# Reordering the head of a transformer block's kernel: loads, layer norm, rotations and maximum units ahead of the first exponential

## The chip, the cores and the metric

The kernel runs on one core of one Trainium2 chip. The metric is the device time of one execution in microseconds. The core has TensorE (matmuls, PE in the rows, with its weight loads as PEld), VectorE (DVE), ScalarE (ACT), GpSimd (POOL), and SyncE (SP), which here issues every DMA.

## The reference

x has 8 batches of 1024 tokens with 256 channels, in f32. A causal attention with 16 heads of 16 channels and rotary embedding is followed by a small network that is applied three times:

```python
x = x + attn(layernorm(x), Wqkv, Wo, bo)          # q and k are rotated by cos/sin tables;
                                                  # softmax(q k^T / 4, causal) v, then @ Wo + bo
h = layernorm(x)
gf = global_net(mean of h over the tokens)
out = h
for _ in range(3):
    tf = coupling_net(out)                        # gelu layers 256 -> 256 -> 128 -> 64 -> 1
    out = out + (0.1 + adaptive_range * ((0.7 * gf + 0.3 * tf) - 0.5) * 2) * twist(out)
x = x + out
```

## The kernel before

**Frames.** Every engine runs the same double loop, `frames`: b from -2 to 8, and in each b 40 ticks (`NX`), with a function `network(b)` ahead of tick 20 (`F_AT`). A tick of batch b holds the scores, exponentials and products with V of one step of its attention, and beside them pieces of other batches: the normalisation and transposes of batch b+2 (`LATER`), the rotations, V and the maximum units of batch b+1 (`NEXT`), the output projection and the network of batch b-1 (`PAST`). Each engine's instructions stand in the order in which the ticks write them out, and semaphores tie the engines together. The frames -2 and -1 have no attention yet: all work in them is the *head*, ahead of the first exponential.

**One bank for the side work.** PSUM has eight banks: 0 to 2 hold maximum units, 3 to 5 scores, 6 the product with V, and 7 all else. `BANK7` says at which tick which piece uses bank 7: `xn` (four transposes into the normalised, transposed x), `rope` (the projection of one eighth of q or k), `v`, `turn` (transpose of a group's maxima), `wo`, `ln2`, `y`. TensorE waits until the piece before has been copied out (`bank7_free`).

**Normalisation.** VectorE makes statistics of eight blocks (`STATS`, L712) and aggregates them (L717). GpSimd makes 1/std in four small steps (`std`, L479 to L485), ScalarE applies them in eight activations (`APPLY`, L606).

**Rotations.** Eight of them make q and k of a batch; rotations 0 to 3 serve head groups 0 and 1, the others groups 2 and 3. ScalarE copies the projection (L575, three buffers `raw`); GpSimd multiplies with cos (`COS`, L505), VectorE shuffles, multiplies with sin and adds (L727, L729, L737); then the result is split into three bf16 parts: the first by ScalarE (`PART0`, L598), the remainder by GpSimd (`REM`, L497), the second by ScalarE (`PART1`, L602), the third by GpSimd (`PART2`, L492). SyncE stores the parts (L383). There are two buffers of parts, and the first part of rotation u waits until the store of rotation u-2 has landed:

```python
                    if 4 * b + u // 2 > 0:
                        act.wait_ge(p_st[u % 2], STORED * (4 * b + u // 2))
```

`rope_unit(t, after)` gives the rotation whose piece stands at tick t; the seven pieces follow the projection by 1, 1, 3, 4, 5, 6 and 7 ticks. In `BANK7` rotations 0 to 3 are three ticks apart.

**Stacks and units.** `load_stack` (`STACKS`) waits for the stores of a half's four rotations and loads, for one head group, the parts of k and q as stacked rows (KS, QS). KS also has three rows of ones, filled once by GpSimd (L547). A *maximum unit* is one product of a block of QS with KS on TensorE (`max_unit`, L861) and the row maximum on VectorE, masked (L755) or plain (L759); three banks take them in turn. A group has 48, a batch 192 units. When a group's 48 are done (L764), its maxima are transposed (`turn_maxima`), negated by ScalarE (L590), split by GpSimd (L511 to L517) and put by SyncE into three more rows of QS (`shift`, L397): scores then come out with the row's maximum taken off. A group's scores wait for that. `units_at(b, t)` says how many units a tick has: in the head 72, spread evenly over ticks 20 to 39 of frame -1, and the other 120 of batch 0 evenly over its ticks 0 to 26.

**Start.** SyncE issues 11 loads of weights and tables, and x of batch 0 after them. TensorE, VectorE, ScalarE and GpSimd wait for all 11 and for all constants, V's fill with ones (L464) among them, before their first frame. The first activation loads ScalarE's table.

Of the kernel before, what the change touches and what calls it, by code (L numbers as in the profile page):

```python
# [13 lines left out]
P = 128  # L14
# [73 lines left out]
PREP = [(kind, k) for kinds in (("xn",), ("rope", "v")) for _, (kind, _, k) in sorted(BANK7.items()) if kind in kinds]  # L88
# [5 lines left out]
def rope_unit(t, after):  # L94

    return next((k for k, at in ROPE_AT.items() if at + after == t), None)

# [30 lines left out]
N_0 = 72  # L128
T_0 = 27
# [6 lines left out]
def units_at(b, t):  # L136

    if b == -1:
        return share(N_0, NX - F_AT, t - F_AT) if t >= F_AT else 0
    if b == 0:  # L140
        return share(AB - N_0, T_0, t) if t < T_0 else share(N_L, NX - T_0, t - T_0)
# [16 lines left out]

STACKS = [(17, NEXT, 0), (20, NEXT, 1), (0, NOW, 2), (3, NOW, 3)]
# [5 lines left out]
BO = {37: range(3), 38: range(3, 5), 39: range(5, 8)}  # L165

# [23 lines left out]
def program(nc, x, wqkv, wo, bo, w1, w2, w3, gw1, gw2, cols, cos_t, sin_t, out):  # L190
    x_v = x.rearrange("b (t p) c -> b p t c", p=P)
    out_v = out.rearrange("b (t p) c -> b p t c", p=P)
    with ExitStack() as ctx:
# [68 lines left out]
        w_ld = sem("w_ld")  # L262
        consts = sem("consts")
        k_ones = sem("k_ones")
# [65 lines left out]
        def prep_at(b, kind, k):  # L330
            return len(PREP) * b + PREP.index((kind, k)) + 1

# [18 lines left out]
        def _(sp):  # L351
            for dst, src in ((wqkv_s, wqkv), (wo_s, wo), (w1_s, w1), (w2_s, w2), (gw1_s, gw1)):
                sp.dma_start(dst[:], src.rearrange("(t p) n -> p t n", p=P)).then_inc(w_ld, 16)
            for dst, src in ((w3_s, w3), (gw2_s, gw2), (col, cols), (bo_s, bo),
                             (cos_s, cos_t), (sin_s, sin_t)):
                sp.dma_start(dst[:], src).then_inc(w_ld, 16)

# [69 lines left out]
            def tick(b, t):  # L427
# [8 lines left out]
                u = rope_unit(t, PART2)  # L436
                if u is not None and live(b + NEXT):
                    store_parts(b + NEXT, u)
                for first, whose, g in STACKS:
# [7 lines left out]
            def network(b):  # L447
# [3 lines left out]
                if live(b + LATER):  # L451
                    load_x(b + LATER)

            frames(tick, network)
# [3 lines left out]
        def _(pool):  # L458
# [5 lines left out]
            g.memset(V[:], 1.0).then_inc(consts, 1)  # L464
            g.memset(sgn[:], 1.0).then_inc(consts, 1)
            pool.wait_ge(consts, 6)
# [6 lines left out]
            pool.wait_ge(consts, 9)  # L473
            pool.wait_ge(w_ld, 16 * 11)
# [13 lines left out]
            def rope(b, t):  # L488
                u = rope_unit(t, PART2)
# [4 lines left out]
                u = rope_unit(t, REM)  # L494
# [4 lines left out]
                u = rope_unit(t, COS)  # L499
                if u is not None:  # L500
                    c = rope_tile(u)[2]
                    pool.wait_ge(prep_ev, prep_at(b, "rope", u))
# [25 lines left out]
            def tick(b, t):  # L528
# [5 lines left out]
                if live(b) and t in BO:  # L534
                    pool.wait_ge(r_ld, 16 * (b + 1))
# [5 lines left out]
                if live(b + LATER) and t == RSTD:  # L541
# [3 lines left out]
                if b == -1 and t == F_AT - 1:  # L545
                    pool.wait_ge(rp_p2, 4)
# [10 lines left out]
        def _(act):  # L557
            a = nc.scalar

            def from_bank7(b, t):  # L560
                kind, batch, k = bank7_at(b, t)
                bank = ps[:, 7, :]
# [13 lines left out]
                elif kind == "v":  # L576
                    a.activation(V[:, batch % 2, 2 * k:2 * k + 2, :, 0:D],
# [7 lines left out]
                elif kind == "turn":  # L585
                    negate(batch, k)

            def negate(b, g):
                act.wait_ge(m_T, NG * b + g + 1)
                a.activation(shf[:, 0], ps[0:HG * TB, 7, 0:P], ACT.Copy, scale=-1.0).then_inc(m_cp, 1)  # L590

            def split(b, t):
                u = rope_unit(t, PART0)
# [5 lines left out]
                u = rope_unit(t, PART1)  # L599
# [9 lines left out]
            def norms(b, t):  # L609
# [4 lines left out]
                if live(b + LATER):  # L614
                    for q in APPLY.get(t, ()):
# [504 lines left out]
```

## Time and profile before

| | us |
|---|---|
| median of 3 runs | 1774.26 |
| lowest, highest | 1772.52, 1778.79 |
| the profiled execution | 1783.64 |
| its span in the trace | 1781.9 |
| busy in the span: PE, DVE, ACT, POOL | 1569.5, 1227.4, 1091.3, 590.4 |

The profile is of one execution. Busy times are sums over the span of each engine's instructions; they say nothing yet of which engine sets the end in a stretch. Times within the trace are microseconds from the span's start.

### The profile page before, as it was taken

Reading aid. Unit: us, or ns where it says so; the run is one execution under the profiler, and the core shown is the slowest. Engines: PE = TensorE matmul, PEld = TensorE weight load, DVE = VectorE, ACT = ScalarE, POOL = GpSimd, SP = SyncE. Lnnn points to the kernel's source line nnn. Section 1 sums busy time; section 2 is a strip of 40 time slices with the busy share of each in tenths; the row PEclk is TensorE's granted clock in tenths of the full one; section 3 lists DMA queues with packets and bytes.
Section 4 is the critical chain, followed back from the end, with each engine's and each line's share of the span. In section 5 each row is a group of like instructions: output and inputs, shape, how many; then the busy total and the mean of one; then the engine's idle time right before and its main releaser. Section 6 shows DMA issues by size and latency. Waiting matters only on the chain.

```text
span 1781.9 us, 25471 instructions
## 1 busy us (share of the span) xinstructions
PE 1569.5 (88%) x8384; PEld 664.7 (37%) x8384; DVE 1227.4 (69%) x3444; ACT 1091.3 (61%) x2167; POOL 590.4 (33%) x878
## 2 busy tenths in 40 slices
PE   3479798999989998999999998999999998899876
PEld 1223333443334433443344433443334432343242
DVE  1488687777877688767877688767877678666123
ACT  2226566765767467665767567675767566665733
POOL 2633344511444025420444026420554016210300
PEclk9769989999999999999999999999999999999978
DMA  2513624340354204550344304550344204400300
GB/s 87 165 59 103 174 63 125 114 128 1 127 130 127 72 13 149 152 143 1 121 121 132 83 2 149 137 167 1 116 114 133 70 1 151 126 13 1 109 13 24
DMA packets 106100, 165.70 MB, mean 93 GB/s; under 512 B 11120, under 2 KB 88048, under 8 KB 99824
## 3 DMA queue, kind: packets, MB, share of 16 engines
q1 hardware_dynamic: 105968, 164.07, 31.3%
q8 instruction: 67, 1.10, 0.3%
q14 instruction: 65, 0.53, 0.1%
HBM read 87.23 MB, written 76.02 MB: 92 GB/s over the span
## 4 chain that ended last, share of the span: by engine, by line
PE 60%; ACT 12%; DVE 10%; POOL 7%; issue 5%; DMA 5%; SPq 1%; ACTq 0%; POOLq 0%; DVEq 0%
PE ps L861 58%; ACT prob L632 5%; DVE ps L755 3%; DVE mx L759 2%; DMA rec<-recip_dram 2%; POOL prob L525 2%; POOL raw L497 2%; ACT prob L685 2%; DMA xn<-in_x 1%; POOL res L537 1%; ACT xn L606 1%; POOL rot L505 1%; DVE swp L727 1%; DVE swp L729 1%; POOL parts L492 1%
## 5 line engine op out<-in xcount | busy, mean ns | idle before, releaser
L632 ACT ACTIVATE prob<-ps 128x512 f32<-128x512 f32 (+1 forms) x1280 | 641.9, 559 | 184.4 <-PE ps L861 179.0
L755 DVE CUSTOM_DVE_ANT_0 ps<-ps,mask 128x128 f32<-128x128 f32 (+3 forms) x1024 | 479.1, 516 | 248.2 <-PE ps L861 245.9
L861 PE MATMUL ps<-KS,QS 96*128 96x512 bf16 (+3 forms) x1536 | 458.1, 338 | 60.6 <-DMA QS<-q_stack_dram 20.8
L525 POOL TENSOR_SCALAR_AFFINE_SELECT prob<-prob 128x256 f32<-128x256 f32 (+1 forms) x384 | 193.2, 508 | 884.5 <-ACT prob L632 884.3
L861 PE MATMUL ps<-QS,KS 99*128 99x512 bf16 (+3 forms) x1536 | 427.2, 334 | 53.9 <-ACT prob L632 41.2
L759 DVE TENSOR_REDUCE mx<-ps 128x1 f32<-128x512 f32 x512 | 324.0, 682 | 84.8 <-PE ps L861 83.1
L861 PE MATMUL ps<-prob,V 128*32 128x512 f32 (+3 forms) x3072 | 321.9, 507 | 25.4 <-ACT osb L624 17.6
L861 PEld LDWEIGHTS ps<-KS,QS 96*128 96x128 bf16 x1536 | 144.8, 99 | 424.4 <-issue 103.5
L861 PEld LDWEIGHTS ps<-QS,KS 99*128 99x128 bf16 x1536 | 141.2, 99 | 232.8 <-ACT prob L632 142.2
L861 PE MATMUL ps<-oT,w_s 128*128 128x512 f32 x384 | 187.1, 610 | 0.0
L861 PE MATMUL ps<-prob,w_s 64*128 64x256 f32 (+2 forms) x576 | 166.4, 483 | 14.4 <-ACT prob L685 9.0
L861 PE MATMUL ps<-xnT,wqkv_s 128*128 128x512 f32 x256 | 132.3, 641 | 4.5 <-ACT raw L575 2.8
L682 ACT ACTIVATE prob<-ps,col 128x512 f32<-128x512 f32 x96 | 65.9, 686 | 92.7 <-PE ps L861 92.7
L861 PEld LDWEIGHTS ps<-prob,V 128*32 128x32 f32 x3072 | 67.5, 108 | 130.8 <-issue 65.0
L505 POOL TENSOR_TENSOR rot<-raw,cos_s 128x512 f32<-128x512 f32 x64 | 88.1, 1376 | 74.0 <-ACT raw L575 73.9
L861 PEld LDWEIGHTS ps<-prob,w_s 64*128 64x128 f32 (+2 forms) x576 | 58.1, 169 | 107.7 <-ACT prob L682 36.8
L861 PEld LDWEIGHTS ps<-oT,w_s 128*128 128x128 f32 x384 | 67.8, 191 | 62.5 <-issue 61.9
L575 ACT ACTIVATE raw<-ps 128x512 f32<-128x512 f32 x64 | 38.2, 597 | 83.3 <-PE ps L861 83.3
L492 POOL TENSOR_TENSOR parts<-raw,parts 128x512 bf16<-128x512 f32 x64 | 74.3, 1162 | 37.3 <-ACT parts L602 37.3
L602 ACT ACTIVATE parts<-raw 128x512 bf16<-128x512 f32 x64 | 40.3, 630 | 67.3 <-POOL raw L497 67.3
L839 DVE TENSOR_TENSOR rec<-raw,oT 128x512 f32<-128x512 f32 x48 | 33.2, 692 | 67.2 <-ACT raw L696 67.2
L497 POOL TENSOR_TENSOR raw<-rot,parts 128x512 f32<-128x512 f32 x64 | 78.5, 1226 | 0.0
(86 smaller groups left out, 1562.1 us busy)
## 6 DMA issues: line engine op xcount, KB each, us to landing
KS<-k_stack_dram SPq DMA_DIRECT2D x32, 768.0 KB, 6.2
QS<-q_stack_dram SPq DMA_DIRECT2D x32, 768.0 KB, 9.3
q_stack_dram<-parts SPq DMA_DIRECT2D x32, 384.0 KB, 2.6
k_stack_dram<-parts SPq DMA_DIRECT2D x32, 384.0 KB, 2.6
heads_dram<-osb SPq DMA_DIRECT2D x24, 512.0 KB, 3.4
xn<-in_x SPq DMA_DIRECT2D x8, 1024.0 KB, 7.1
q_stack_dram<-parts SPq DMA_DIRECT2D x32, 256.0 KB, 3.0
k_stack_dram<-parts SPq DMA_DIRECT2D x32, 256.0 KB, 2.9
```

The lines of the kernel that those rows point to most:

```text
L492: g.tensor_tensor(parts[:, u % 2, 2], raw[:, (8 * b + u) % 3], parts[:, u % 2, 1], ALU.subtract).then_inc(rp_p2, 1)
L497: g.tensor_tensor(raw[:, (8 * b + u) % 3], rot[:, u % 2], parts[:, u % 2, 0], ALU.subtract)\
L505: g.tensor_tensor(rot[:, u % 2], raw[:, (8 * b + u) % 3], cos_s[:, c * CW:(c + 1) * CW], ALU.mult).then_inc(rp_cos, 1)
L525: g.affine_select(out=block_in, in_=block_in, compare_op=ALU.is_ge, fill=0.0, base=0, pattern=[[0, 2], [0, n], [1, P]], channel_multiplier ...
L575: a.activation(raw[:, n % 3], bank, ACT.Copy).then_inc(prep_ev, 1)
L602: a.activation(parts[:, u % 2, 1], raw[:, (8 * b + u) % 3], ACT.Copy).then_inc(rp_p1, 1)
L632: a.activation(prob[:, buffer(b, step, pair), h % 2, 0:w], ps[:, s_bank(n), 0:w], ACT.Exp, scale=float(D) ** -0.5).then_inc(s_free, 1)
L682: a.activation(h1[:, c, half], ps[:, 3 + 2 * c + half, :], ACT.Gelu, bias=col[:, B1 + half:B1 + half + 1]).then_inc(f_act, 1)
L685: a.activation(h2[:, c], ps[:, 3 + 2 * c, :], ACT.Gelu, bias=col[:, B2:B2 + 1])\
L755: v.tensor_tensor_reduce(out=bank, in0=bank, in1=mask[:, off:off + w], scale=1.0, scalar=NEG, op0=ALU.add, op1=ALU.max, accum_out=dst).the ...
L759: v.tensor_reduce(out=dst, in_=bank, axis=AX.X, op=ALU.max)\
L861: return t_.matmul(dst, lhsT, rhs, start=first, stop=last)
```

## The change

It redoes the frames -2 and -1 and the spread of batch 0's units.

- x is loaded first, then Wqkv, then the tables of cos and sin, each with a semaphore of its own; the other weights follow, and are waited for where they are first used. V's fill comes behind the other constants and is waited for by the first copy into V. ScalarE makes a one-column exponential first.
- In these two frames the side work takes banks 3 to 7 in turn (`bank_at`); the first score waits until they are free.
- All eight rotations of batch 0 stand two ticks apart (ticks 0 to 14 of frame -1), then the four pieces of V (15 to 18).
- Both stacks of the first half are asked for at tick 14. The fill of KS's ones moves from tick 19 of frame -1 to frame -2, behind the first `std`.
- 48 units stand in ticks 20 to 25, eight to a tick, and their turn at tick 26; 14 more units follow, one to a tick. Batch 1's statistics stand at ticks 26 to 28, its activations at 30 to 33, its transposes at 34 to 37.
- x of batch 1 is loaded at `network(-1)`, as before; by SyncE's order this now comes behind the stores of seven rotations.
- Batch 0 makes the other 130 units: five a tick in ticks 0 to 21, four a tick in ticks 22 to 26.

```diff
+BANK7_M1 = {2 * k: ("rope", NEXT, k) for k in range(8)} | {15 + k: ("v", NEXT, k) for k in range(4)}
+BANK7_M1 |= {26: ("turn", NEXT, 0)} | {34 + k: ("xn", LATER, k) for k in range(4)}
...
-    kind, whose, k = (BANK7_0 if b == 0 else BANK7).get(t, (None, 0, 0))
+    kind, whose, k = {-1: BANK7_M1, 0: BANK7_0}.get(b, BANK7).get(t, (None, 0, 0))
...
+EARLY = [(b, t) for b in (-2, -1) for t in range(NX) if bank7_at(b, t)[0]]
+
+
+def bank_at(b, t):
+    return 3 + EARLY.index((b, t)) % 5 if b < 0 else 7
...
+ROPE_AT_0 = {k: t for t, (kind, _, k) in BANK7_M1.items() if kind == "rope"}
...
-N_0 = 72
-T_0 = 27
+
+UNITS_M1 = [0] * F_AT + [8] * 6 + [1] * 14
+UNITS_0 = [5] * 7 + [5] * 15 + [4] * 5
...
+STACKS_M1 = [(14, NEXT, 0), (14, NEXT, 1)]
 STACKS = [(17, NEXT, 0), (20, NEXT, 1), (0, NOW, 2), (3, NOW, 3)]
...
+STATS_M1, AGGR_M1, RSTD_M1 = {26: range(3), 27: range(3, 6), 28: range(6, 8)}, 28, 29
+APPLY_M1 = {30: range(2), 31: range(2, 4), 32: range(4, 6), 33: range(6, 8)}
...
+            load_x(0)
+            sp.dma_start(wqkv_s[:], wqkv.rearrange("(t p) n -> p t n", p=P)).then_inc(qkv_ld, 16)
+            for dst, src in ((cos_s, cos_t), (sin_s, sin_t)):
+                sp.dma_start(dst[:], src).then_inc(rot_ld, 16)
+            for dst, src in ((wo_s, wo), (w1_s, w1), (w2_s, w2), (gw1_s, gw1)):
+                sp.dma_start(dst[:], src.rearrange("(t p) n -> p t n", p=P)).then_inc(w_ld, 16)
+            for dst, src in ((w3_s, w3), (gw2_s, gw2), (col, cols), (bo_s, bo)):
+                sp.dma_start(dst[:], src).then_inc(w_ld, 16)
...
-            g.memset(V[:], 1.0).then_inc(consts, 1)
             g.memset(sgn[:], 1.0).then_inc(consts, 1)
...
-            pool.wait_ge(consts, 9)
-            pool.wait_ge(w_ld, 16 * 11)
+            g.memset(V[:], 1.0).then_inc(v_ones, 1)
+            pool.wait_ge(consts, 8)
...
-                if b == -1 and t == F_AT - 1:
-                    pool.wait_ge(rp_p2, 4)
+                if b == -2 and t == RSTD:
+                    pool.wait_ge(n1_rs, 4)
                     g.memset(KS[ROWS:ROWS_S], 1.0).then_inc(k_ones, 1)
...
-            act.wait_ge(w_ld, 16 * 11)
-            act.wait_ge(wbc, 4)
-            act.wait_ge(consts, 9)
+            act.wait_ge(consts, 8)
+            a.activation(table[:, 1:2], power[:, 0:1], ACT.Exp)
...
                 if n == 1:
                     pe.wait_ge(k_ones, 1)
+                    for bank in range(3, 7):
+                        bank7_free(bank)
```

The small products of weight columns on VectorE move to `network(-1)`.

## Rows read from the trace of the kernel before

**Rows 1.** Windows: length, busy PE, PEld, DVE, ACT, POOL, then PEclk, DMA, GB/s.

```profile
0.00:134.40 134.40, 69.54 (x171) 29.94 (x172) 65.42 (x188) 30.13 (x55) 58.61 (x50) 0.81 0.34 105
134.40:205.00 70.60, 66.79 (x408) 26.17 (x412) 56.73 (x172) 49.08 (x99) 28.05 (x40) 0.98 0.44 125
...
211.00:215.00 4.00, 3.89 (x10) 2.03 (x11) 1.38 (x2) 2.39 (x4) 0.44 (x2) 0.53 1.00 295
```

**Rows 2.** Chain of waits, batch 0's first twenty ticks, shares by line.

```profile
by line: PE ps L861 66.9%; DVE ps L755 8.7%; DVE mx L759 8.3%; DVE swp L729 5.4%; DVE swp L727 3.2%; ACT prob L632 2.7%; issue 1.2%; POOL prob L525 0.9%; DVE rot L737 0.8%; ACT osb L624 0.7%; DVE mx L755 0.5%; DVE mt L755 0.5%; ACTq L631 0.
```

**Rows 3.** Timeline, start to first rotation: start, us, instruction, idle before.

```profile
1.29 0.45 SPq L353 DMA_DIRECT2D wo_s<-in_wo  x1
...
1.68 6.93 POOL L464 MEMSET V<- 128x8192 f32 x1
...
6.20 0.43 SPq L361 DMA_DIRECT2D xn<-in_x  x1
...
14.61 2.71 DVE L712 BATCH_NORM_STATS2 stats<-xn 128x6 f32<-128x256 f32 x8 [2.33 <-DMA xn<-in_x]
17.35 0.64 DVE L717 BATCH_NORM_AGGREGATE mv<-stats 128x2 f32<-128x6 f32 x8
...
20.94 1.28 ACT L606 ACT_TABLE_LOAD   x1 [20.94 <-POOL shift_n L485]
22.23 4.04 ACT L606 ACTIVATE xn<-xn,shift_n,rstd 128x256 f32<-128x256 f32 x8
...
31.56 0.60 ACT L566 ACTIVATE xnT<-ps 128x512 f32<-128x512 f32 x1 [1.21 <-PE ps L883]
...
36.03 0.60 ACT L575 ACTIVATE raw<-ps 128x512 f32<-128x512 f32 x1 [3.87 <-PE ps L861]
```

**Rows 4.** Timeline, rotations of batch 0.

```profile
47.96 0.74 DVE L727 STREAM_SHUFFLE swp<-raw 128x512 f32<-128x512 f32 x1
...
48.53 1.26 POOL L505 TENSOR_TENSOR rot<-raw,cos_s 128x512 f32<-128x512 f32 x1
...
48.73 1.61 DVE L729 TENSOR_TENSOR swp<-swp,sin_s 128x512 f32<-128x512 f32 x1
...
49.76 1.60 POOL L497 TENSOR_TENSOR raw<-rot,parts 128x512 f32<-128x512 f32 x1
50.38 1.52 DVE L737 TENSOR_TENSOR rot<-rot,swp 128x512 f32<-128x512 f32 x1
...
52.10 1.16 POOL L492 TENSOR_TENSOR parts<-raw,parts 128x512 bf16<-128x512 f32 x1 [0.74 <-ACT parts L602]
...
57.07 0.63 ACT L598 ACTIVATE parts<-rot 128x512 bf16<-128x512 f32 x1 [0.36 <-DMA q_stack_dram<-parts]
```

**Rows 5.** Timeline: ones rows of KS, first stack, first unit.

```profile
61.00 13.75 POOL L547 MEMSET KS<- 3x16384 bf16 x1
...
64.78 0.65 SPq L391 DMA_DIRECT2D KS<-k_stack_dram  x1
...
73.57 0.39 PE L861 MATMUL ps<-KS,QS 96*128 96x128 bf16 x2 [16.34 <-DMA QS<-q_stack_dram]
```

**Rows 6.** Timeline: first group's maxima, its shift, the first exponential.

```profile
120.46 0.57 DVE L764 TENSOR_TENSOR mt<-mx 128x16 f32<-128x16 f32 x1
...
126.02 1.83 SPq L397 DMA_DIRECT2D QS<-shp  x3
...
134.39 2.39 ACT L632 ACTIVATE prob<-ps 128x512 f32<-128x512 f32 x4 [2.12 <-PE ps L861]
```

**Rows 7.** DMA issues of the first 20 us: KB, us to landing.

```profile
wo_s<-in_wo SPq DMA_DIRECT2D x1, 256.0 KB, 4.6
```

**Rows 8.** The page's costliest groups: the maximum units.

```profile
L755 DVE CUSTOM_DVE_ANT_0 ps<-ps,mask 128x128 f32<-128x128 f32 (+3 forms) x1024 | 479.1, 516 | 248.2 <-PE ps L861 245.9
L861 PE MATMUL ps<-KS,QS 96*128 96x512 bf16 (+3 forms) x1536 | 458.1, 338 | 60.6 <-DMA QS<-q_stack_dram 20.8
...
L759 DVE TENSOR_REDUCE mx<-ps 128x1 f32<-128x512 f32 x512 | 324.0, 682 | 84.8 <-PE ps L861 83.1
```

More of the change, by code:

```diff
@@ L435, in tick @@
                     shift(*turned)
-                u = rope_unit(t, PART2)
+                u = rope_unit(b + NEXT, t, PART2)
                 if u is not None and live(b + NEXT):
                     store_parts(b + NEXT, u)
-                for first, whose, g in STACKS:
+                for first, whose, g in STACKS if b >= 0 else STACKS_M1:
                     if t == first and live(b + whose):
@@ L540, in tick @@
                     std(2 * (b + PAST) + c, 1, slice(4 * c, 4 * c + 4), n2_mv, n2_rs)
-                if live(b + LATER) and t == RSTD:
+                if live(b + LATER) and t == (RSTD_M1 if b == -1 else RSTD):
                     std(b + LATER, 0, slice(0, TB), n1_mv, n1_rs)
@@ L561, in from_bank7 @@
                 kind, batch, k = bank7_at(b, t)
-                bank = ps[:, 7, :]
+                bank = ps[:, bank_at(b, t), :] if kind else None
                 if kind in ("xn", "rope", "v"):
@@ L576, in from_bank7 @@
                 elif kind == "v":
+                    if batch == 0 and k == 0:
+                        act.wait_ge(v_ones, 1)
                     a.activation(V[:, batch % 2, 2 * k:2 * k + 2, :, 0:D],
@@ L614, in norms @@
                 if live(b + LATER):
-                    for q in APPLY.get(t, ()):
+                    for q in (APPLY_M1 if b == -1 else APPLY).get(t, ()):
                         apply(b + LATER + 1, 0, xn, q, n1_rs, n1)
@@ L725, in rotate @@
                         dve.wait_ge(rp_rot, 8 * b + u)
+                    if b == 0 and u == 0:
+                        dve.wait_ge(rot_ld, 32)
                     dve.wait_ge(prep_ev, prep_at(b, "rope", u))
@@ L857, in _, with bank7_free @@
             made = 0
-            bank7 = {}
+            bank7 = {bank: {} for bank in range(3, 8)}
             def mm(dst, lhsT, rhs, first, last):
                 return t_.matmul(dst, lhsT, rhs, start=first, stop=last)
-            def bank7_free():
-                for name, value in bank7.items():
+            def bank7_free(bank=7):
+                for name, value in bank7[bank].items():
                     pe.wait_ge({"prep_ev": prep_ev, "m_cp": m_cp, "x2": x2, "t2_ev": t2_ev, "y_add": y_add,
@@ L867, in bank7_free @@
                                value)
-                bank7.clear()
+                bank7[bank].clear()
             def into_bank7(b, t):
                 kind, batch, k = bank7_at(b, t)
-                bank = ps[:, 7, :]
-                if kind == "turn":
-                    turn_maxima(batch, k)
-                    return
                 if kind is None:
                     return
-                bank7_free()
+                at = bank_at(b, t)
+                bank = ps[:, at, :]
+                if kind == "turn":
+                    turn_maxima(batch, k, at)
+                    return
+                bank7_free(at)
                 if kind == "xn":
@@ L886, in into_bank7 @@
                     which, tile, c = rope_tile(k)
+                    if batch == 0 and k == 0:
+                        pe.wait_ge(qkv_ld, 16)
                     pe.wait_ge(prep_ev, prep_at(batch, "xn", 2 * c + 1))
@@ L897, in into_bank7 @@
                 elif kind == "wo":
+                    if batch == 0 and k == 0:
+                        pe.wait_ge(w_ld, 16 * 8)
+                        pe.wait_ge(wbc, 4)
                     pe.wait_ge(o_nrm, 3 * batch + 2 + k // 2)
```

104 lines of the change are left out of this document (57 added, 47 removed).

## The prediction

> **What bounds the kernel now.** I read the view by windows first, cut at the first exponential. Before it lie 134.4 us in which TensorE is busy 69.5 us and VectorE 65.4; in the 70.6 us behind it, batch 0's first twenty ticks, TensorE is busy 66.8 us at a granted clock of 0.98 [rows 1]. So the kernel has a head that no engine bounds, and a body that TensorE nearly fills. The chain of work in that body names TensorE for 67% and VectorE's lines for about 27% [rows 2]. The change touches the head and the spread of the maximum units over batch 0; batches 1 to 7 keep their order. So the gain is that by which the first exponential comes earlier, less what batch 0 pays for units it now has to make itself.
>
> The timeline of the head, in order of time: x is the twelfth transfer issued, at 6.20, and VectorE's statistics start at 14.61; the aggregate ends at 17.99, ScalarE can load its table at 20.94 and starts the eight normalising activations at 22.23; each transpose group waits for the one bank (idle 1.21 for a copy of 0.60); the first rotation's copy is at 36.03 [rows 3]. Then come rotations, where one GpSimd step takes 1.26, 1.60 or 1.16 us, and VectorE's multiply and add 1.61 and 1.52 [rows 4]. The first stack is asked for at 64.78, and the first unit runs at 73.57, having waited for it [rows 5]. Last come the 72 units with all else in between: the first group's maxima at 120.46, the first exponential at 134.39 [rows 6].
>
> **The change, step by step** (times of the new head from the span's start).
>
> *x first.* x takes the first issue, which I put at about 0.8, a first issue's place. The nearest row for 1 MB from an empty queue is Wo, issued second: with it 1 MB had been moved, and it landed 4.6 us after an issue at about 1.3 [rows 3, 7]. So x is in at about 5.9; the far bound is x's own 8.4 from issue (6.20 to 14.61) [rows 3], 9.2. Moving V's fill of 6.93 us on GpSimd behind the constants costs nothing while it ends before the aggregate does: it would start at 1.68, as now [rows 3], plus about 1 for the constants that go ahead of it, and end at 2.7 + 6.93 = 9.6, against 5.9 + 2.71 + 0.64 + 0.05 = 9.3. GpSimd's first step may be 0.3 late.
>
> *Normalising.* From statistics to ScalarE's start took 20.94 - 14.61 = 6.33; the table load (1.28) now lies ahead of it, under the load of x [rows 3]. So ScalarE starts at about 12.3 and GpSimd is free then as well.
>
> *The ones rows of KS.* This memset of 13.75 us [rows 5] moves from behind rotation 3 to here: GpSimd is taken from 12.2 to 26.0. Queued behind it is rotation 0's cosine product. From the first normalising activation to the first rotation copy the old order took 36.03 - 22.23 = 13.8, so the copy would be there at 26.1 at the latest, and some microseconds sooner with five banks. The memset is therefore what ends last: the five banks give nothing here that it doesn't take back.
>
> *Rotations.* Cosine 0 ends at 27.3. Then VectorE does add 0, shuffle 1, multiply 1, add 1 (1.52 + 0.74 + 1.61 + 1.52 = 5.4; 3.0 if each took the shuffle's 0.74), because ScalarE's order puts the first part of rotation u+1 ahead of the second part of rotation u. With two ScalarE parts (0.63 each), GpSimd's 1.16 and hand-offs, the third part of rotation 0 ends at 27.3 + 5.4 + 2.5 = 35 (32.7 at the low bound). From there a new wait sets the pace. There are two buffers of parts, so the first part of rotation u+2 waits until the store of rotation u has landed; and with rotations two ticks apart, that first part stands *ahead* of the second part of rotation u+1 on ScalarE. With three ticks between them it stood behind it. The row for it: a third part began at 52.10 and ended at 53.26, and the first part that waited for its store began at 57.07, its last 0.36 idle on that transfer: 3.8 us. One turn of the loop is 3.8 + 0.63 (first part) + 0.63 + 0.1 + 1.16 (second part, third part) = 6.3 us [rows 4]. In the old head the third parts of two rotations in a row were 4.7 us apart by the same steps (one rotation's cosine, remainder and third part, 4.0, with a hand-off of 0.7). The four rotations that the stacks need end at 35 + 3 x 6.3 = 53.9, and are stored at 57.7. Without the landing in the loop GpSimd's 1.26 + 1.60 + 1.16 = 4.0 would set it, and the stacks would start 6.9 sooner.
>
> *Stacks and units.* From the first load issue to the first unit took 73.57 - 64.78 = 8.8 [rows 5], with the same two transfers in front; x of batch 1 is no longer between them, so it may be 1.4 less. I take 8.8: first unit at 66.5. The 48 units now run with nothing between them. VectorE is what they wait for: 32 masked ones at 479.1/1024 = 0.47 and 16 plain ones at 324.0/512 = 0.63, 25.1 us, against TensorE's 458.1/1536 = 0.30 each [rows 8]. With the first product and the last maximum (0.57 [rows 6]) the group is ready at 66.5 + 0.3 + 25.1 + 0.6 = 92.5.
>
> *The tail ahead of the first exponential.* Two chains start there. The turn: from maxima to the end of the shift's issues took 127.85 - 121.03 = 6.8 [rows 6], some 2 more to land: ready by about 102. The other is batch 1's normalisation, now entirely behind the 48 units: statistics and aggregate 2.71 + 0.64 with three units between, 4.1; aggregate to ScalarE 20.94 - 17.99 = 2.95; eight activations 4.04; then the last two transpose groups and the last copy, 1.2 + 0.3 + 0.6 [rows 3], and a score of 0.4 to 0.6: 13.8. TensorE reaches the first score behind these transposes, so this one ends last: first exponential at 92.5 + 13.8 = 106.3. That is 134.4 - 106.3 = 28.1 sooner.
>
> *Given back in batch 0.* 62 units instead of 72 lie ahead, and the new spread puts 100 instead of 88 into the first twenty ticks, 12 more. Where TensorE is the chain one costs 0.30, where VectorE is, 0.52 (25.1/48): 12 x (0.67 x 0.30 + 0.27 x 0.52) = 4.1 [rows 2, 8]; nothing if gaps take them all, 6.3 if VectorE sets every tick. And TensorE now comes to the first score out of a pause. Where the old kernel restarts after one, at 211, the granted clock is 0.53 (the lower level, 1.2 GHz) for 4 us with TensorE busy 3.89 of it [rows 1]: 1.9 lost. The Trainium skill's "TensorE: Matmul & The Clock Gate" ("Loop structure matters more than you think") says that long waits between matmuls leave TensorE running cold. By that rule a closely packed head that ends in a wait restarts slow; without it this term would be nothing and the sum 1.9 better. The row at 211 agrees.
>
> **Sum.** 28.1 - 4.1 - 1.9 = 22.1 us. The profiled execution took 1783.64 (span 1781.9 and 1.7 around it), so it would take 1761.5. It stands 9.4 over the median of the runs shown, 1774.26; the gain taken from the median gives 1752.
>
> Best bounds: 2.3 from rotation 0, 1.4 from the stack, 1.1 from units back to back, 1.3 from the tail, and nothing given back: 28.1 + 6.1 = 34. Worst: x 3.3 later, the loop 0.9 longer three times, the stack 3 later, 6.3 for the units, twice the cold restart: 28.1 - 9 - 6.3 - 3.8 = 9.
>
> **The rivals.**
> - *The stores don't pace the rotations*, because they land within the GpSimd work of the next one. For it: the idle time seen on such a store is only 0.36 [rows 4]. Against: only because the old order had other work ahead of it. 6.9 more: 1745. Chance 0.12.
> - *Batch 0 takes half of it back.* The group whose scores start at tick 10 now has its last unit in tick 6, one tick ahead of its turn; if VectorE, busy 56.7 of 70.6 [rows 1], lags, TensorE waits in order at that turn. VectorE then sets every tick (6.3), and one 6.8 us turn chain is exposed once: 28.1 - 6.3 - 6.8 - 1.9 = 13: 1761. Chance 0.20.
> - *The change doesn't carry through*: batch 0 gives back all but 5 us. That needs a wait in batch 0 for something fixed in time, and the late stacks of groups 2 and 3 are the only one: stored by about 85, they are loaded well before tick 7. 1771. Chance 0.05.
> - *Slower*: the stores, on the same queue as all loads, land late. The place is the wait of a first part for its buffer; the price is three landings. It decides once a landing takes 3.8 + 22.1/3 = 11.2 us; at 14 each the time is 1752 + 3 x 10.2 = 1783. Loads of a stack needed 8.8 under traffic [rows 5], but after the first loads nothing else is on the queue. Chance 0.04.
>
> **Chances.** The sum as worked out 0.59, the four rivals 0.12, 0.20, 0.05, 0.04. A measurement of this kernel can tell about 0.3%, 5.3 us. Faster: 0.59 + 0.12 + 0.20 = 0.91, less 0.02 for batch 0 taking more than rival two says: 0.89; the same 0.07; slower 0.04. The range goes from the best bound of the sum, 1740, to just past rival two, 1764; what it leaves out is the last two rivals and the far ends.
>
> **What would show it.** Right: statistics at about 6; the 13.75 us memset from about 12 to 26 with GpSimd's first product right behind it; third parts 6.3 apart, ScalarE idle on the stores ahead of each first part; first unit near 66; VectorE solid for 25 us; maxima at about 92; first exponential near 106; the clock about 0.5 there. Batch 0's first twenty ticks take about 76 us instead of 70.6. Wrong: rotations 4 us apart (rival one), a TensorE wait at tick 7 (rival two), a first exponential past 130 (slower).

## The result and the profile after

The changed kernel takes 1753.87 us (median of 4 runs, 1749.76 to 1762.2), the kernel before 1776.53 (4 runs): ratio 0.9881, 95% interval 0.9848 to 0.9913. 1752 was forecast. Faster by more than 0.3%, as forecast with 0.89. The profiled execution took 1757.38, span 1755.6, 26.3 less than before; by the medians it is 22.7, since the profiled execution of the kernel before (1783.64) lies 7.1 over its median and that of the changed kernel 3.5.

The first view is that by windows: one stretch ahead of the first exponential, one of the length that [rows 1] has behind it, and the restart that answers to the one at 211.

```profile
0.00:108.40 108.40, 64.18 (x161) 29.27 (x162) 60.36 (x174) 29.91 (x56) 58.12 (x50) 0.70 0.54 157
108.40:179.00 70.60, 66.29 (x397) 25.12 (x396) 59.57 (x181) 48.68 (x97) 27.68 (x39) 1.00 0.27 82
...
188.00:192.00 4.00, 4.00 (x11) 2.22 (x10) 1.38 (x2) 2.39 (x4) 0.84 (x2) 0.50 0.98 295
```

The head is 26.0 us shorter: the first exponential comes at 108.38 instead of 134.39 [rows 6]. In the stretch behind it TensorE is nearly as busy as before, at a granted clock of 1.00 instead of 0.98, and VectorE has 59.6 us of work in it instead of 56.7: the units that moved there.

The timeline of the start, against [rows 3] (start, us, instruction, idle before):

```profile
0.79 0.46 SPq L384 DMA_DIRECT2D xn<-in_x  x1
...
2.65 6.92 POOL L503 MEMSET V<- 128x8192 f32 x1
...
6.60 2.71 DVE L750 BATCH_NORM_STATS2 stats<-xn 128x6 f32<-128x256 f32 x8 [6.60 <-DMA xn<-in_x]
...
12.84 4.04 ACT L642 ACTIVATE xn<-xn,shift_n,rstd 128x256 f32<-128x256 f32 x8 [9.89 <-POOL shift_n L515]
12.86 13.75 POOL L581 MEMSET KS<- 3x16384 bf16 x1
...
20.14 0.60 ACT L609 ACTIVATE raw<-ps 128x512 f32<-128x512 f32 x1 [1.25 <-PE ps L904]
...
21.64 0.69 DVE L769 TENSOR_TENSOR swp<-swp,sin_s 128x512 f32<-128x512 f32 x1
...
26.69 2.49 POOL L537 TENSOR_TENSOR rot<-raw,cos_s 128x512 f32<-128x512 f32 x2
```

x lands 5.8 us after its issue, and statistics start 8.0 sooner. ScalarE starts normalising at 12.84, with no table load ahead of it. GpSimd goes straight from the normalisation into the fill of ones, until 26.61. The first rotation's copy is there at 20.74, and GpSimd's first product waits another 6 us for GpSimd itself.

The rotations, against [rows 4]: GpSimd's third parts, and a first part on ScalarE.

```profile
35.10 1.24 POOL L522 TENSOR_TENSOR parts<-raw,parts 128x512 bf16<-128x512 f32 x1 [1.81 <-ACT parts L638]
...
40.19 0.63 ACT L634 ACTIVATE parts<-rot 128x512 bf16<-128x512 f32 x1 [3.15 <-DMA q_stack_dram<-parts]
...
41.42 1.15 POOL L522 TENSOR_TENSOR parts<-raw,parts 128x512 bf16<-128x512 f32 x1 [1.67 <-ACT parts L638]
...
46.39 0.63 ACT L634 ACTIVATE parts<-rot 128x512 bf16<-128x512 f32 x1 [3.13 <-DVE rot L777]
...
47.62 1.15 POOL L522 TENSOR_TENSOR parts<-raw,parts 128x512 bf16<-128x512 f32 x1 [2.53 <-ACT parts L638]
...
53.82 1.15 POOL L522 TENSOR_TENSOR parts<-raw,parts 128x512 bf16<-128x512 f32 x1 [2.53 <-ACT parts L638]
```

The third parts start 6.2 us apart, and the first part between the first two waited 3.15 us for the store of rotation 0. The next one waited 3.13, and the profile names VectorE there, whose add for the next rotation happened to end just then. By the program this first part needs the add before that one, which had ended at 40.54, so what it waited for is the store of rotation 1: it starts 3.82 after the end of rotation 1's third part, and the one at 40.19 started 3.85 after the end of rotation 0's. GpSimd and VectorE have gaps in each turn.

From the stacks to the first exponential, against [rows 5, 6]:

```profile
58.81 0.65 SPq L414 DMA_DIRECT2D KS<-k_stack_dram  x1
...
67.63 0.50 PE L904 MATMUL ps<-KS,QS 96*128 96x128 bf16 x3 [8.26 <-DMA QS<-q_stack_dram]
...
77.24 0.63 ACT L634 ACTIVATE parts<-rot 128x512 bf16<-128x512 f32 x1 [14.85 <-DMA q_stack_dram<-parts]
...
87.49 0.67 SPq L384 DMA_DIRECT2D xn<-in_x  x1
...
92.19 0.17 DVE L804 TENSOR_TENSOR mt<-mx 128x16 f32<-128x16 f32 x1
...
94.45 1.08 DVE L750 BATCH_NORM_STATS2 stats<-xn 128x6 f32<-128x256 f32 x3 [2.08 <-DMA xn<-in_x]
...
94.89 1.83 SPq L420 DMA_DIRECT2D QS<-shp  x3
```

```profile
101.01 4.04 ACT L642 ACTIVATE xn<-xn,shift_n,rstd 128x256 f32<-128x256 f32 x8 [7.83 <-POOL shift_n L515]
...
107.97 0.38 PE L904 MATMUL ps<-QS,KS 99*128 99x512 bf16 x1 [0.21 <-ACT xnT L600]
...
108.38 2.21 ACT L668 ACTIVATE prob<-ps 128x512 f32<-128x512 f32 x4 [0.62 <-PE ps L904]
```

The first unit comes 8.8 us after the first load. The 48 units take 24.4 us; in the old head the same group took from 73.57 to 120.46. This is the largest part of the gain: the first unit comes 5.9 us sooner, the time from it to the group's maxima is 24.6 instead of 46.9, and the time from the maxima to the first exponential 2.3 longer, 26.0 in all. It is read from the two traces; no run puts the old spread of these units back. At 77.24 a first part has waited 14.85 us: its store went into the queue behind the four stack loads. That pushes x of batch 1, whose issue stands behind the stores of seven rotations, to 87.49, and the statistics wait 2.08 us for it. The shift's last issue ends at 96.72. TensorE reaches the first score only at 107.97, behind the last transposes and their copy: batch 1's normalisation is the chain there.

### The profile page after: what moved, and what is told of

Its sections match the earlier page's. It is cut to its first block, busy times and chain, and to the rows that moved or that the text cites. A ratio compares the mean times of both kernels' runs of the same rounds, so it can differ in the third digit from the quotient of the medians.

```text
span 1755.6 us, 25475 instructions
## 1 busy us (share of the span) xinstructions
PE 1560.3 (89%) x8384; PEld 662.3 (38%) x8384; DVE 1228.4 (70%) x3444; ACT 1090.5 (62%) x2168; POOL 589.2 (34%) x878
## 4 chain that ended last, share of the span: by engine, by line
PE 58%; ACT 13%; DVE 10%; POOL 8%; issue 6%; DMA 5%; SPq 1%; ACTq 0%; POOLq 0%; DVEq 0%
PE ps L904 56%; ACT prob L668 6%; DVE ps L795 3%; DVE mx L799 2%; POOL prob L557 2%; ACT prob L724 2%; POOL res L571 1%; POOL raw L527 1%; DMA rec<-recip_dram 1%; DMA q_stack_dram<-parts 1%; DMA xn<-in_x 1%; POOL rot L537 1%; ACT xn L642 1%; DVE swp L767 1%; POOL parts L522 1%
## 5 line engine op out<-in xcount | busy, mean ns | idle before, releaser
L904 PE MATMUL ps<-xnT,wqkv_s 128*128 128x512 f32 x256 | 121.9, 602 | 0.9 <-ACT raw L609 0.5
L904 PE MATMUL ps<-wqkv_s,xnT 128*128 128x256 f32 x256 | 76.5, 452 | 11.8 <-ACT raw L609 11.8
L638 ACT ACTIVATE parts<-raw 128x512 bf16<-128x512 f32 x64 | 40.2, 628 | 59.7 <-POOL raw L527 59.6
```

The lines of the kernel that those rows point to most:

```text
L638: a.activation(parts[:, u % 2, 1], raw[:, (8 * b + u) % 3], ACT.Copy).then_inc(rp_p1, 1)
L904: return t_.matmul(dst, lhsT, rhs, start=first, stop=last)
```

## The experiments

All are edits of the changed kernel. Times of the head are from each run's own trace; "tick 19" is the time from the first exponential to the fourth copy of the attention output, which stands in tick 19 of batch 0. Each ratio is to the kernel before on the same chip.

| run | first exponential | tick 19 | median | ratio, 95% interval |
|---|---|---|---|---|
| before | 134.39 | 71.2 | 1776.53 | 1 |
| the change | 108.38 | 73.7 | 1753.87 | 0.9881 [0.9848, 0.9913] |
| x last | 116.64 | 73.7 | 1759.31 | 0.9932 [0.9908, 0.9957] |
| one bank | 125.08 | 73.7 | 1771.61 | 0.9988 [0.9971, 1.0004] |
| second part first | 100.89 | 72.5 | 1747.41 | 0.9844 [0.9816, 0.9873] |
| normalisation early | 99.74 | 72.3 | 1744.56 | 0.9829 [0.9795, 0.9864] |
| ones late | 111.55 | 72.3 | 1756.17 | 0.9884 [0.9848, 0.9920] |
| ones late, columns early | 103.72 | 73.8 | 1746.13 | 0.9848 [0.9820, 0.9876] |
| 72 units | 109.41 | 68.5 | 1750.64 | 0.9871 [0.9847, 0.9895] |
| 72 units, even | 109.70 | 69.3 | 1749.82 | 0.9867 [0.9844, 0.9890] |
| the same, stacks late | 109.72 | 69.4 | 1746.53 | 0.9836 [0.9813, 0.9859] |
| the same, VectorE behind | 116.54 | 71.9 | 1759.33 | 0.9915 [0.9900, 0.9931] |
| four together | 88.18 | 74.6 | 1735.16 | 0.9781 [0.9757, 0.9804] |
| four together, 72 units | 93.23 | 68.5 | 1734.64 | 0.9774 [0.9751, 0.9797] |

The intervals are some 0.3% wide to either side, so a step of a few microseconds is read from the traces' heads, where the same code repeats to about 0.4 us up to the maxima, and not from the medians. Behind the first exponential it repeats less well: the eight runs with the changed kernel's own spread of units, the change among them, take 72.3 to 74.6 to tick 19.

**x last.** What loading x first is worth.

```diff
-            load_x(0)
             sp.dma_start(wqkv_s[:], wqkv.rearrange("(t p) n -> p t n", p=P)).then_inc(qkv_ld, 16)
...
+            load_x(0)
             frames(tick, network)
```

> Only x's place among the loads changes: last of the twelve instead of first. Theory (the whole head hangs on x, one for one): statistics at about 14.6 instead of 6.6, and maxima and first exponential later by the same 8 us, at 116; about 8 us slower in all. Rival (the fill of ones, the stores or the stack loads have slack that takes it in): first exponential later by less than 4 us.

Statistics at 14.42, the fill of ones at 20.68, the first unit 8 us later, the first exponential 8.3 later at 116.64; 5 us in the medians, 9 by the ratios. The head hangs on x one for one.

**One bank.** What the five banks are worth.

```diff
 def bank_at(b, t):
-    return 3 + EARLY.index((b, t)) % 5 if b < 0 else 7
+    return 7
```

> Only the banks change: all side work of the head goes through bank 7 again, in the new order. The prediction's sentence (the five banks give nothing that the fill of ones doesn't take back): first exponential within 2 us of 108.4. Rival (the banks are needed further on: with one bank TensorE's V pieces wait for ScalarE's copies, which stand behind first parts that wait for stores queued behind the stack loads, and TensorE comes to the units only behind its last V piece): rotations unchanged within 2 us, but the first unit at 84 to 88 instead of 67.6, first exponential at 123 to 128 and about 16 us slower in all.

The rotations hardly move: the first third part starts at 34.22, even sooner. But the first exponential comes 16.7 us later, and the whole kernel is as slow as before within its interval. (By the traces its tick 19 still comes 6.8 us sooner than before; the one trace of the kernel before is of an execution over its median, so the medians decide.) The timeline shows where, at the pieces of V:

```profile
76.25 0.58 ACT L613 ACTIVATE V<-ps 128x512 f32<-128x512 f32 x1
...
76.88 3.71 PE L904 MATMUL ps<-wqkv_s,xnT 128*128 128x256 f32 x8 [7.37 <-ACT V L613]
...
83.11 0.33 PE L904 MATMUL ps<-KS,QS 96*128 96x128 bf16 x3
```

TensorE idles 7.37 us until ScalarE has copied the second piece of V out of the one bank, at 76.25; that copy stands behind a first part that waits for the store queued behind the stack loads. TensorE's order puts the units behind the last piece, so they start at 83.11 instead of 67.63. The prediction's "the five banks give nothing here" holds for the rotations alone; without them nearly all of the gain is gone. The banks are what lets TensorE run ahead of ScalarE to the units.

**Second part first.** The store's landing out of the loop.

```diff
+                def first():
                     u = rope_unit(b, t, PART0)
...
+                def second():
                     u = rope_unit(b, t, PART1)
...
+                for part in (second, first) if b == 0 else (first, second):
+                    part()
```

> Only ScalarE's order within a tick changes for batch 0's rotations: the second part of rotation u ahead of the first part of rotation u+1. Theory (the store's landing sits in the loop because the waiting first part stands ahead of the second part): the landing is then shared by two rotations, 3.8 + 0.6 + 1.2 + 1.3 + 1.2 = 8.1 us for two, so third parts come 4 us apart on average instead of 6.2 and the first also 1 to 2 us sooner; the first unit at about 60 instead of 67.6 and the first exponential at 100 to 102 instead of 108.4. Rival (GpSimd and VectorE, slowing each other, set the pace by themselves, or the copies into raw do): still about 6 us apart, first exponential at 107 to 109.

```profile
33.12 1.60 POOL L522 TENSOR_TENSOR parts<-raw,parts 128x512 bf16<-128x512 f32 x1
...
37.92 1.60 POOL L522 TENSOR_TENSOR parts<-raw,parts 128x512 bf16<-128x512 f32 x1
...
47.42 1.15 POOL L522 TENSOR_TENSOR parts<-raw,parts 128x512 bf16<-128x512 f32 x1
```

Third parts start 4.8 us apart instead of 6.2, the first one 2 us sooner, and the first exponential comes at 100.89, 7.5 sooner, as expected. The pace fell short of the 4 us that were expected, and the first unit came at 62.30 instead of about 60: ScalarE still waits 1.6 for single stores. GpSimd's three steps back to back would be 4.0 [rows 4]; what makes up the rest of the 4.8 was not taken apart.

**Normalisation early.** What the tail of the head is worth.

```diff
-STATS_M1, AGGR_M1, RSTD_M1 = {26: range(3), 27: range(3, 6), 28: range(6, 8)}, 28, 29
-APPLY_M1 = {30: range(2), 31: range(2, 4), 32: range(4, 6), 33: range(6, 8)}
+STATS_M1, AGGR_M1, RSTD_M1 = {9: range(3), 11: range(3, 6), 13: range(6, 8)}, 15, 16
+APPLY_M1 = {17: range(8)}
...
+                if b == -1 and t == 0:
+                    sp.wait_ge(prep_mm, 4)
+                    load_x(1)
```

> Only batch 1's normalisation moves: its x is asked for at tick 0 of frame -1, behind the last transpose of batch 0, its statistics stand at ticks 9, 11 and 13, the aggregate at 15, GpSimd's steps at 16 and the eight activations at 17, all ahead of the 48 units; its transposes stay where they are. Theory (from the 48th unit to the first exponential the normalisation of batch 1 is the chain, 16 us, with 2.1 us of waiting for its x): the turn is then what ends last, with its shift landing about 6.5 us behind the maxima; first exponential at 99 to 101 instead of 108.4, maxima still at about 92. Rival (the turn and the 14 units take as long anyway, or the early statistics delay the rotations by as much): first exponential at 106 or later.

```profile
91.92 0.18 DVE L807 TENSOR_TENSOR mt<-mx 128x16 f32<-128x16 f32 x1
...
99.33 0.38 PE L907 MATMUL ps<-QS,KS 99*128 99x512 bf16 x1 [0.17 <-ACT xnT L603]
...
99.74 2.17 ACT L671 ACTIVATE prob<-ps 128x512 f32<-128x512 f32 x4 [0.62 <-PE ps L907]
```

Maxima at 91.92, almost as before, and the first exponential 7.6 us behind them instead of 16.0. The statistics in the rotations cost nothing there (third parts 6.2 apart, the fourth at 53.67). Of the single steps that were added to the change, this is the largest.

**Ones late.** What the fill of ones costs in its new place. It is moved behind rotation 7's cosine.

```diff
-                if b == -2 and t == RSTD:
-                    pool.wait_ge(n1_rs, 4)
+                if b == -1 and t == 16:
+                    pool.wait_ge(rp_cos, 8)
                     g.memset(KS[ROWS:ROWS_S], 1.0).then_inc(k_ones, 1)
```

> Only the fill of KS's three rows of ones moves: from behind the first normalisation on GpSimd to tick 16 of frame -1, behind the cosine product of rotation 7, where GpSimd waits for a store. In the changed kernel GpSimd's first product follows the fill at 26.69 us although its input is there at 20.74. Theory (the fill is what ends last ahead of the rotations): the first product starts at about 20.8 and everything behind it, the first exponential too, comes 5 to 6 us sooner, at 102 to 103 instead of 108.4; the third parts stay 6.2 us apart. Rival (the stores pace the head and swallow it, or the fill in its new place delays rotation 5 and with it the load of batch 1's x): the first exponential stays within 2 us of 108.4.

Neither came. The rotations start at 21.43 and the first unit at 63.18, 4.4 sooner, as the theory has it; but the maxima come at 97.14, 5 us later, and the first exponential at 111.55. The timeline between:

```profile
58.99 13.75 POOL L581 MEMSET KS<- 3x16384 bf16 x1
...
60.12 12.70 DVE L844 TENSOR_SCALAR w_s<-den,col 128x128 f32<-128x128 f32 x1
60.31 12.56 DVE L845 TENSOR_SCALAR gw_s<-den,col 64x128 f32<-64x128 f32 x1
...
63.18 0.50 PE L904 MATMUL ps<-KS,QS 96*128 96x128 bf16 x3 [8.47 <-DMA QS<-q_stack_dram]
...
72.92 0.28 DVE L795 CUSTOM_DVE_ANT_0 ps<-ps,mask 128x128 f32<-128x128 f32 x1
```

Two of VectorE's small products of weight columns (L844, L845; 0.28 and 0.27 us in the changed kernel) last 12.70 and 12.56 us and end with GpSimd's fill, at 72.8. All units stand behind them on VectorE: the first three products of units are done at 63.7, the first maximum starts at 72.92. A new theory followed: such a product cannot run beside the fill, a unit can.

**Ones late, columns early.** The same, with those products moved to tick 39 of frame -2.

```diff
+                if b == -2 and t == NX - 1:
+                    columns()
...
-                if b == -1:
-                    columns()
```

> The run with the late fill of ones, and in it only VectorE's four small products of weight columns move: from behind rotation 7 to behind the first aggregate, where GpSimd runs nothing long. In the run with the late fill two of them took 12.7 us and ended with GpSimd's fill, and all 48 units waited behind them on VectorE. Theory (such a product on VectorE cannot run while GpSimd's fill does; the units can): units start at about 63 and run through, maxima at 87 to 88, first exponential at 103 to 104. Rival (VectorE's units are held by the fill as well): maxima at 97 as in that run, first exponential at 111.

```profile
14.32 0.29 DVE L846 TENSOR_SCALAR w_s<-den,col 128x128 f32<-128x128 f32 x1 [4.51 <-DMA bo_s<-in_bo]
14.53 0.27 DVE L847 TENSOR_SCALAR gw_s<-den,col 64x128 f32<-64x128 f32 x1
```

```profile
58.99 13.75 POOL L581 MEMSET KS<- 3x16384 bf16 x1
...
63.37 0.30 DVE L795 CUSTOM_DVE_ANT_0 ps<-ps,mask 128x128 f32<-128x128 f32 x1 [3.17 <-PE ps L904]
```

The two products take 0.29 and 0.27 again, and the units run under the fill, the first masked maximum in its usual 0.30. First exponential at 103.72: the fill of ones costs the changed kernel 4.7 us, and is better placed late if VectorE's products are out of its way.

**72 units.** Ten more units ahead of the first exponential.

```diff
-UNITS_M1 = [0] * F_AT + [8] * 6 + [1] * 14
-UNITS_0 = [5] * 7 + [5] * 15 + [4] * 5
+UNITS_M1 = [0] * F_AT + [8] * 6 + [2] * 10 + [1] * 4
+UNITS_0 = [5] * 7 + [4] * 15 + [5] * 5
```

> Only the spread of the maximum units changes: 72 instead of 62 ahead of the first exponential (24 instead of 14 behind the turn, two to a tick in ticks 26 to 35), and 120 in batch 0 at 5, 4 and 5 a tick, so 95 instead of 100 in its first twenty ticks. Theory (VectorE and TensorE wait for batch 1's normalisation there, so that the ten fit into it, and each unit in batch 0 costs about 0.2 to 0.35): first exponential at 108 to 110, the stretch from it to the score of tick 20 shorter than 79.9 by 1 to 2. Rival (the ten are paid in full ahead of the first exponential): 6 us later there, 114, and slower in all by about 4.

First exponential 1.0 later, tick 19 5.2 us sooner behind it (so is the first exponential of tick 20, where 1 to 2 were expected): five units fewer there, and another kind of them at first, since the ten that moved are 512 wide. The ten fit almost free into the wait for batch 1's normalisation.

**72 units, even.** The unit counts that the kernel before has in ticks 0 to 26 of batch 0, tick by tick, in the new kernel.

```diff
-UNITS_0 = [5] * 7 + [4] * 15 + [5] * 5
+UNITS_0 = [(i + 1) * 120 // 27 - i * 120 // 27 for i in range(27)]
```

> The run with 72 units ahead, with the other 120 spread evenly over ticks 0 to 26 of batch 0 as in the kernel before (88 instead of 95 in the first twenty ticks). From the first exponential to the fourth copy of the attention output (tick 19) the kernel before takes 71.2 us with this spread, the changed kernel 73.7 with its own, the run with 72 units 68.5. Theory (the spread over the ticks sets that stretch): 71 us again, so that the even spread costs 2.6 of it against 5, 4 and 5. Rival (what made the stretch of before slower was VectorE still being behind at the first exponential, or its late stacks): 67 to 68.5 us.

69.3 us to tick 19, between the two: the spread explains 0.8 of it, and neither theory fits whole. Cut at the copies of the output, the first and the third stretch take 16.2 and 26.1 us in the kernel before and 16.0 and 26.1 in this run. Nearly all of the difference lies in the middle one; by windows, first the kernel before, then this run:

```profile
150.60:179.50 28.90, 26.37 (x143) 9.55 (x142) 23.96 (x62) 18.30 (x39) 12.26 (x19) 0.94 0.14 45
```

```profile
125.70:153.00 27.30, 24.76 (x143) 9.15 (x142) 23.80 (x62) 18.11 (x39) 12.28 (x19) 1.00 0.15 47
```

28.9 us at a granted clock of 0.94 against 27.3 at 1.00, with TensorE's work the same (143 matmuls). A mean of 0.94 between the two levels loses 0.06 x 28.9 = 1.7 us of work, which is the difference. This is not a mark of the old order: the run of four together below, whose batch 0 is the changed kernel's, shows the same clock in the same stretch, where the changed kernel takes 27.5 us at 1.00.

```profile
106.50:135.30 28.80, 26.29 (x146) 10.02 (x146) 23.29 (x73) 18.11 (x38) 12.72 (x19) 0.94 0.14 46
```

**The same, stacks late; the same, VectorE behind.** Two causes that could have made that stretch slower before.

```diff
+                        if b == 0 and g == 2:
+                            sp.wait_ge(s_mm, HG)
```

> The run with 72 units and the even spread, in which only the loads of the stacks of groups 2 and 3 wait for the scores of tick 0, as late as in the kernel before (1.4 us behind its first exponential). That run takes 69.3 us from the first exponential to the copy at tick 19 and 235.8 to frame 1's network, the kernel before 71.2 and 241.2 with the same units at the same ticks. Theory (the late stacks, or their traffic, cost the kernel before this): 71 and 240 to 241. Rival (they don't): 69.3 and 236 within 1.

69.4, each copy within 0.1 of the run without the wait: the stacks were early enough before. (By frame 1's network the two runs differ by 2.8, 238.6 and 235.8, but only in ticks 28 to 35, with the same code; that far behind the head such a difference tells nothing.)

```diff
-UNITS_M1 = [0] * F_AT + [8] * 6 + [2] * 10 + [1] * 4
+UNITS_M1 = [0] * F_AT + [8] * 6 + [0] * 10 + [6] * 4
```

> The run with 72 units and the even spread, in which only the 24 units behind the turn move to ticks 36 to 39, so that VectorE comes to the first exponential still behind, as in the kernel before, where its reductions of the head end 3 us past it. Theory (that lag is what the first stretch of the kernel before pays): 71 us to the copy at tick 19 and 240 to 241 to frame 1's network, with the first exponential itself some 5 us later. Rival (it isn't): 69.3 and 236 within 1.

71.9 us, and the 2.6 more lie ahead of the first copy (18.6 instead of 16.0). By windows, first the run with 72 units and the even spread, then this one:

```profile
109.70:125.70 16.00, 15.98 (x94) 7.19 (x92) 12.94 (x40) 11.70 (x24) 6.46 (x9) 1.00 0.02 6
```

```profile
116.50:135.10 18.60, 18.58 (x94) 8.22 (x92) 12.95 (x40) 11.93 (x24) 6.48 (x9) 0.85 0.00 1
```

TensorE is busy throughout in both, with the same 94 matmuls; the granted clock is 0.85 instead of 1.00. It stayed at the lower level until 122 us, 5.5 behind the first exponential. So the 2.6 are a slow clock and not VectorE's lag, and the theory is not borne out: the kernel before had that lag too (its reductions run on without a gap until 2.9 us past the first exponential, here 2.0), at a clock of 1.00, and lost nothing there (16.2).

**Four together**: the edits of ones late, columns early, second part first and normalisation early, with one wait more, since GpSimd's fill now follows batch 1's normalisation.

```diff
                 if b == -1 and t == 16:
                     pool.wait_ge(rp_cos, 8)
+                    pool.wait_ge(n1_rs, 8)
```

> Four changes together: the fill of ones late, the products of weight columns early, the second part ahead of the first on ScalarE for batch 0's rotations, and batch 1's x and normalisation ahead of the units. Theory (each takes out a wait of its own in one row of waits, so they add): first unit at 57 to 59, maxima at about 82, first exponential at 89 to 92, and 1740 less some 10 us in the median, a ratio of 0.975 or less to the kernel before. Rival (without the fill and the landing, GpSimd's and VectorE's rotations pace the head and part of the four is not paid twice): first exponential at 95 or later.

```profile
80.09 0.17 DVE L814 TENSOR_TENSOR mt<-mx 128x16 f32<-128x16 f32 x1
...
88.18 2.17 ACT L678 ACTIVATE prob<-ps 128x512 f32<-128x512 f32 x4 [0.62 <-PE ps L914]
```

1735.16 us, ratio 0.9781: the first exponential 20.2 us sooner than in the changed kernel, just below the 89 to 92 that were expected, and the median 18.7; the ratio stayed short of the 0.975 that was expected. Alone the steps gave 4.7, 7.5 and 8.6, together 20.8: they lie in a row and add.

**Four together, 72 units.** The two lines of the run with 72 units, on top of the four.

> The four changes together, and 72 units ahead of the first exponential as in the run on units alone (120 in batch 0 at 5, 4 and 5 a tick). There the first exponential came 1.0 us later and the frame 1 network 4.2 sooner, because the ten units fitted into the wait for batch 1's normalisation. Here that wait is gone. Theory (the ten, all 512 wide, now cost VectorE 6 us behind the turn, of which some 5 show, and give back 5 in batch 0): first exponential at 91 to 94 instead of 88.2, the time as in the run of the four together within 3 us. Rival (a unit costs more in batch 0 than ahead of it anywhere): faster by 3 us or more, the frame 1 network at 329 or sooner instead of 332.3.

1734.64, the same within what can be told. The ten units now cost 5.05 ahead of the first exponential and give back 6.1 to tick 19. Frame 1's network starts at 329.5, close to the 329 of the rival, but the medians decide: with the wait for the normalisation gone, no difference can be told between the two places.

## Why the prediction was right

The sum came out within 2 us of the median, and within 4.2 by the profiled execution's own time (26.3 instead of 22.1). Of these 26.3, 23.5 are there at tick 19 (26.0 less 2.5); the other 2.8 come behind it and were not explained. Step by step:

- *x first*: in at 6.5 instead of 5.9; GpSimd's first step at 10.17, as the later x allows (V's fill had ended at 9.57). Worth 8.3 by the run with x last.
- *The ones rows*: from 12.86 to 26.61, forecast 12.2 to 26.0, and what ended last ahead of the rotations. The 1.21 that the prediction reads as the transposes' wait for the one bank is ScalarE's wait for the transposes [rows 3]; the sum uses it only as the time of a transpose group. The fill's price, which the prediction didn't name, is 4.7. The sentence on the banks that goes with it was too narrow, as the run with one bank shows.
- *Rotations*: the third part of rotation 0 ended at 36.3 (35), then 6.2 a turn (6.3), each with a wait for a store; the run with the other order on ScalarE shortens the turn, as the mechanism says.
- *Stacks and units*: 8.8 from load to unit, as taken; first unit at 67.63 (66.5); 24.4 instead of 25.1 for the units; maxima at 92.36 (92.5).
- *Tail*: 16.0 instead of 13.8. The term left out is batch 1's x: the prediction priced the stores behind the stack loads only for the stacks of groups 2 and 3, but x's issue stands behind them too, and statistics waited 2.1 us.
- *Given back*: 6.0 was forecast; the view from first exponential to tick 19 shows 2.5. Three parts make it up. Twelve units more cost 73.7 - 69.3 = 4.4 against the even spread (4.1 was forecast; 3.0 to 4.5 by the other runs with the changed kernel's spread at a clock of 1.00 throughout): TensorE is busy 69.3 us instead of 65.5 and idle 0.6 longer. In this idle time is the one wait that stands near rival two's place, 1.6 us for the second group's shift ahead of the first score of tick 10; the run with the even spread waits 1.2 for VectorE's maxima instead. The cold restart of 1.9 did not come: that step of the prediction failed. And the kernel before lost 1.8 in that stretch at a lower clock, which didn't come back.

So the forecast of the gain at the first exponential was 2.1 too high, and that of the loss behind it 3.5 too high; they offset each other in part.

The cold restart failed in this way. The granted clock around the first score of the changed kernel:

```profile
104.00:106.00 2.00, 2.00 (x10) 1.77 (x9) 1.22 (x4) 2.00 (x6) 0.00 (x0) 0.50 1.06 291
106.00:108.00 2.00, 1.79 (x9) 1.10 (x7) 1.25 (x5) 1.19 (x3) 0.00 (x0) 0.73 0.99 246
108.00:110.00 2.00, 1.96 (x8) 0.84 (x9) 2.00 (x7) 1.58 (x4) 0.42 (x1) 1.00 1.02 242
```

TensorE did come out of a pause (2.2 us idle ahead of the first transpose, at 101.75), and the transposes of batch 1 ran at the lower level, 1.2 GHz, with TensorE busy nearly all the time. Between 106 and 108 the clock rose to 2.4 GHz, and the first score stands at 107.97: the cold stretch fell on the transposes, and the sum had charged it to the scores. The restart at 188, behind which scores follow at once, is cold as ever (0.50). The Trainium skill's "TensorE: Matmul & The Clock Gate" ("Loop structure matters more than you think") says that TensorE goes cold over long waits between matmuls; the trace agrees.

That the rise came just ahead of the first score is in part luck. In the run with VectorE behind the same transposes stand ahead of it, and the clock rose 5.5 us behind the first exponential, which cost 2.6. With one bank it was still at the lower level in the window below, though the first exponential had come at 125.08:

```profile
126.00:128.00 2.00, 2.00 (x5) 0.98 (x4) 1.81 (x5) 1.49 (x3) 0.42 (x1) 0.50 0.02 4
```

Its stretch to the first copy took 19.6 us instead of 18.3. So the term was of the right kind and size, but whether it falls on the scores differs from order to order.

What stays open is when the clock rises, and why it fell to 0.94 in the middle stretch in the executions of two kernels and not in the others; no run here takes the clock away alone.

## What to carry to other kernels

Follow a new order engine by engine to the next wait *in front of* each instruction: two pieces that trade places on one engine (first part, second part) decided whether a 3.8 us landing is paid once or in every turn, and one load queued behind a store queued behind bulk loads was 2 us late at the far end of the head. When the waits of a prologue lie in a row, each is worth its full length and they add; look for the next one after each cut. A buffer that seems to give nothing where it was put may carry its gain at another place, so take it away alone before calling it worthless. And compare the granted clock of two stretches before an engine is blamed for their difference: here 1.7 and 2.6 us were the clock.

## What was not expected of the hardware

While GpSimd filled three partitions (13.75 us), two of VectorE's products of an SBUF tile with a column, 128x128 and 64x128 in f32, lasted 12.70 and 12.56 us and ended with the fill, against 0.28 and 0.27 otherwise; one run, ones late, shows it. Other instructions of VectorE ran beside the same fill at their own speed: a multiply of two SBUF tensors in 0.69 (at 21.64 in the changed kernel), and in the run with the columns early masked maxima that read PSUM and SBUF in 0.30 to 0.74. The Trainium skill's "Advanced Engine Details and Errata" ("VectorE Performance Modes") says that GpSimd's instructions and VectorE's in the two-port modes block each other, and "GPSIMD Engine Reference" ("Key points") adds VectorE's instructions with two SBUF inputs. The trace doesn't show in which mode the two products ran; if in a two-port one, it agrees on the first, for as long as GpSimd's instruction lasts and though that touches three partitions; on the second, which makes no exception, it differs for a fill: the multiply with two SBUF inputs was not slowed by it, while beside GpSimd's own two-input products the same multiply took 1.61 [rows 4].
